# Heads turned inside the value projection, sums between the output halves, and eight light row chunks made during the late attention

### What does this kernel compute?

```python
# per core: x [4096, 1024]; mod = silu(c) @ wmod -> sa, ca, ga, sb, cb, gb
h = layernorm(x) * (1 + ca) + sa
cross, diag, extra = exp(clip(h @ k1.T + p1)), exp(clip(h @ k2.T)), exp(clip(h @ k3.T))   # 16 heads
values = h @ value_weight                                   # [4096, 16 * 64]
num = cumsum(cross * values) * p2e * extra + values * diag
den = cumsum(cross) * p2e * extra + diag
x = x + ga * ((num / den) @ output_weight)

h = layernorm(x) * (1 + cb) + sb
light = gelu(rms_norm(h) @ light_w1 + b1) @ light_w2 + b2   # 1024 -> 512 -> 1024, all rows
s = h @ routing_token                                       # 50 steps of coordinate descent, top 1024 rows
heavy = gelu(rms_norm(h[top]) @ heavy_w1 + b1) @ heavy_w2 + b2   # 1024 -> 4096 -> 1024
y = x + gb * (light + scatter(heavy))
```

### Which lines change?

In attention slots after the first two, the heads of the chunk before are turned between the sixth and the last two of the eight steps of the value projection, and the cumulative sums stand between the two halves of the output projection. The second normalized rows of chunks 0 to 7 are made in attention slots 23 to 31, one a slot on each engine, through one pair of buffers (`h2`, `outbf`), spilled to `d_h`, and reloaded for the light stage. The two light matrices are cast to bfloat16 in device memory during the attention and loaded from there. The 36 routing steps ahead of the light loop follow one another, and the loop takes two steps at a place instead of three, so that the digit search starts in slot 15 instead of 10. Some semaphores are merged.

```diff
+NPRE = 8
+PRE_AT = 23
...
-    T["hl"] = (T["outbf"], T["hbf"], T["hT"], T["outT"])
+    T["hl"] = (T["hbf"], T["hT"], T["outT"], T["outbf"])
...
+    def spill(n):
+        e.wait_ge(S["hh"], n + 1)
+        e.dma_start(T["d_h"][n * 128:(n + 1) * 128, :], T["hl"][n % 4] if n >= NPRE else T["outbf"]).then_inc(S[f"sp{n % 4}"], 16)
+
+    def reload(n):
+        if n < 4:
+            done, count = (("hn_tp", NCH), ("vals", NCH), ("o_b", NCH), (f"sp{(NPRE - 1) % 4}", 16 * ((NPRE - 1) // 4 + 1)))[n]
+            e.wait_ge(S[done], count)
+        else:
+            e.wait_ge(S["l_tp"], n - 3)
+        e.wait_ge(S[f"sp{n % 4}"], 16 * (n // 4 + 1))
+        e.dma_start(T["hl"][n % 4], T["d_h"][n * 128:(n + 1) * 128, :]).then_inc(S[f"rl{n % 4}"], 16)
+
+    for n in range(NPRE):
+        spill(n)
+    for n in range(4):
+        reload(n)
...
+    for n in range(4, NPRE):
+        reload(n)
...
+    e.dma_start(T["d_lw1"], T["lw1"]).then_inc(S["cast1"], 16)
+    e.dma_start(T["d_lw2"], T["lw2"]).then_inc(S["cast1"], 16)
...
+    for n in range(NPRE):
+        inv_norm(n)
+    e.wait_ge(S["vals"], NCH)
+    e.wait_ge(S["cast1"], 96)
...
@@ ScalarE, attention slot c
             second_rstd(0)
+        if PRE_AT < c <= PRE_AT + NPRE:
+            norm_sq(c - PRE_AT - 1)
...
+        if PRE_AT < c <= PRE_AT + NPRE:
+            norm_scale(c - PRE_AT - 1)
...
@@ VectorE
-PRE_POPS = 2
-SLOT_POPS = 3
-PRE_PLACES = 3 * 2 + 4 * 3
-DIG_SLOT = -(-(3 * NITER - PRE_POPS * PRE_PLACES) // (4 * SLOT_POPS))
+PRE_POPS = 36
+SLOT_POPS = 2
+DIG_SLOT = -(-(3 * NITER - PRE_POPS) // (4 * SLOT_POPS))
...
             residual_b(c - 2)
+        if PRE_AT <= c < PRE_AT + NPRE:
+            second_scale(c - PRE_AT)
         shares_open(c)
...
             first_shift(RSTD_AT[c])
+        if PRE_AT <= c < PRE_AT + NPRE:
+            second_shift(c - PRE_AT)
...
-    for n in (3, 4, 5):
-        second_scale(n)
-        pop(PRE_POPS)
-        second_shift(n)
-        pop(PRE_POPS)
...
-    for n in (6, 7, 8, 9):
-        s = n - 6
+    for s in range(4):
         w = T["v_lw2b"][:, s * 1024:(s + 1) * 1024]
         e.tensor_tensor(w, w, T["GBb2"], ALU.mult).then_inc(S["lwf"], 1)
-        pop(PRE_POPS)
-        second_scale(n)
-        pop(PRE_POPS)
-        second_shift(n)
-        pop(PRE_POPS)
+    second_scale(NPRE + 1)
+    second_shift(NPRE + 1)
+    pop(PRE_POPS)
...
@@ TensorE, attention slot c
-        val_proj(c, 4, 8)
+        val_proj(c, 4, 6)
+        if c > 1:
+            heads_turn(c - 1)
+        val_proj(c, 6, 8)
...
-        if c > 0:
-            heads_turn(c - 1)
+            heads_turn(0)
         if c + 1 < NCH:
             turn(c + 1)
-        cumulate(c)
         if c == 1:
             e.wait_ge(S["folded"], 8)
         if c > 0:
-            out_project(c - 1)
+            out_project(c - 1, 0)
+        cumulate(c)
+        if c > 0:
+            out_project(c - 1, 1)
```

More of the change, by code:

```diff
@@ L120, in _declare @@
     d("d_h", [N, D], BF16, kind="Internal")
+    d("d_lw1", [D, DL], BF16, kind="Internal")
+    d("d_lw2", [DL, D], BF16, kind="Internal")
     d("d_hw1", [D, DH], BF16, kind="Internal")
@@ L296, in sp_program @@
     e.dma_start(T["lb2f"], T["lb2"]).then_inc(S["lb2"], 16)
-    e.dma_start(T["lists"], T["c_lists"]).then_inc(S["iota"], 16)
+    e.dma_start(T["lists"], T["c_lists"]).then_inc(S["jsh"], 16)
     e.dma_start(T["jsh"], T["c_jsh"]).then_inc(S["jsh"], 16)
[L300 to L305, removed]
+    for n in range(4, NPRE):
+        reload(n)
     for c in range(NCH):
-        if c + 8 < NCH:
+        if NPRE <= c + 8 < NCH:
             spill(c + 8)
@@ L341, in pool_program @@
         e.dma_start(T["OWb"][:, k * 2048:(k + 1) * 2048].rearrange("p (s o) -> p s o", s=2),
-                    T["OW"][k * 256:(k + 1) * 256, :].rearrange("(s p) o -> p s o", p=128)).then_inc(S[f"ow{k}"], 16)
+                    T["OW"][k * 256:(k + 1) * 256, :].rearrange("(s p) o -> p s o", p=128)).then_inc(S[f"ow{k // 2}"], 16)
     e.wait_ge(S["modf_mm"], 1)
@@ L353, in pool_program @@
         e.dma_start(T["d_hw2"][p * 1024:(p + 1) * 1024, :], T["hw2"][p * 1024:(p + 1) * 1024, :]).then_inc(S["cast2"], 16)
[L355 to L359, removed]
     def inv_norm(n):
@@ L368, in inv_norm @@
         e.tensor_tensor(T["knc"][:, j:j + 1], T["n2g"][:, j:j + 1], T["kcol"][:, 3:4], ALU.pow).then_inc(S["kn"], 1)
-    inv_norm(0)
+    for n in range(NPRE):
+        inv_norm(n)
+    e.wait_ge(S["vals"], NCH)
+    e.wait_ge(S["cast1"], 96)
+    e.dma_start(T["v_lw1b"].rearrange("p (s o) -> p s o", s=8),
+                T["d_lw1"].rearrange("(s p) o -> p s o", p=128)).then_inc(S["lw1"], 16)
+    e.dma_start(T["v_lw2b"].rearrange("p (s o) -> p s o", s=4),
+                T["d_lw2"].rearrange("(s p) o -> p s o", p=128)).then_inc(S["lw2"], 16)
     e.wait_ge(S["car"], NCH - 1)
@@ L374, in pool_program @@
     e.dma_start(T["usqb"], T["c_usq"][:, 128:256]).then_inc(S["usq"], 16)
-    for n in range(1, 9):
-        inv_norm(n)
-    for n in range(9, NCH):
+    for n in range(NPRE, NCH):
         inv_norm(n)
@@ L383, in pool_program @@
                     e.wait_ge(S[f"y{k}"], 16 * (p + 1))
-                e.wait_ge(S["cast1"], 64)
+                e.wait_ge(S["cast1"], 96)
                 e.dma_start(T["v_hw1b"][:, p * 8192:(p + 1) * 8192].rearrange("p (s o) -> p s o", s=8),
@@ L484, in second_var @@
             e.wait_ge(S["sq2"], c)
-        if c >= NCH - 2:
-            e.wait_ge(S["hn_tp"], NCH)
-        e.activation(T["jkA"] if c < NCH - 2 else T["hbf"], xrow(T, c), AF.Square, bias=T["nm"][:, c:c + 1],
+        if c == PRE_AT - 2:
+            e.wait_ge(S["ln_sq"], NCH - NBN)
+        e.activation(T["jkA"] if c < PRE_AT - 2 else T["jkB"], xrow(T, c), AF.Square, bias=T["nm"][:, c:c + 1],
                      accum_out=T["vc"][:, c:c + 1]).then_inc(S["sq2"], 1)
@@ L513, in norm_sq @@
         if n == 0:
[L514 to L522, removed]
+            e.wait_ge(S["sq2"], PRE_AT - 2)
+        if 1 <= n < NPRE:
+            e.wait_ge(S[f"sp{(n - 1) % 4}"], 16 * ((n - 1) // 4 + 1))
+        if n >= NPRE:
             e.wait_ge(S[f"sp{n % 4}"], 16 * (n // 4))
             e.wait_ge(S["l_tp"], n - 3)
-        e.activation(T["hl"][n % 4], T["h2t"][j], AF.Square, scale=1.0 / 32.0,
+        tile = T["h2t"][j] if n >= NPRE else T["h2"]
+        row = T["hl"][n % 4] if n >= NPRE else T["outbf"]
+        e.activation(row, tile, AF.Square, scale=1.0 / 32.0,
                      accum_out=T["n2c"][:, j:j + 1]).then_inc(S["n2"], 1)
@@ L531, in norm_scale @@
         e.wait_ge(S["n2"], n + 1)
-        e.activation(T["hl"][n % 4], T["h2t"][j], AF.Identity,
+        tile = T["h2t"][j] if n >= NPRE else T["h2"]
+        row = T["hl"][n % 4] if n >= NPRE else T["outbf"]
+        e.activation(row, tile, AF.Identity,
                      scale=T["knc"][:, j:j + 1]).then_inc(S["hh"], 1)
@@ L574, in act_program @@
     second_var(NCH - 2)
-    norm_sq(0)
     second_var(NCH - 1)
     second_rstd(1)
-    norm_scale(0)
     e.wait_ge(S["s1"], NCH)
@@ L581, in act_program @@
     e.activation(T["GBb2"], T["h2x"], AF.Copy, scale=2.0).then_inc(S["gb_ev"], 1)
-    norm_sq(1)
     e.wait_ge(S["es_in"], 1)
@@ L585, in act_program @@
     e.wait_ge(S["es"], 1)
-    e.wait_ge(S["s1"], NCH)
     for q in range(4):
@@ L607, in act_program @@
     e.wait_ge(S["lg"], 16)
[L608 to L619, removed]
+    for c in range(4):
+        stage_h(c)
     light_gelu(0, 0)
     light_gelu(0, 1)
-    norm_sq(6)
-    norm_scale(5)
     stage_h(4)
     light_gelu(0, 2)
-    norm_sq(7)
-    norm_scale(6)
     stage_h(5)
@@ L630, in act_program @@
     norm_sq(8)
-    norm_scale(7)
     stage_h(6)
@@ L674, in routing_dve @@
     e.tensor_scalar(T["vv"], T["es"], T["pTOT"][:, 0:1], None, ALU.min).then_inc(S["rt_own"], own.up())
-    e.wait_ge(S["jsh"], 16)
+    e.wait_ge(S["jsh"], 32)
     for r in range(NDIG):
@@ L717, in routing_dve @@
     e.tensor_copy(T["slot_i32"], T["tF"]).then_inc(S["rt_own"], own.up())
-    e.wait_ge(S["iota"], 16)
     e.wait_ge(S["rt_own"], own.n)
@@ L896, in out_gain @@
             w = T["OWb"][:, s * 1024:(s + 1) * 1024]
-            e.wait_ge(S[f"ow{s // 2}"], 16)
+            e.wait_ge(S[f"ow{s // 4}"], 32)
             e.scalar_tensor_tensor(w, w, 2.0, T["v_GAb"], ALU.mult, ALU.mult).then_inc(S["folded"], 1)
@@ L1010, in second_scale @@
     def second_scale(n):
-        h = T["h2t"][n % 2]
-        if n == 1:
+        h = T["h2t"][n % 2] if n >= NPRE else T["h2"]
+        if n == 0:
+            e.wait_ge(S["sbr"], 1)
+        if n == NPRE + 1:
             e.wait_ge(S["gb_ev"], 1)
-        if n >= 2:
+        if 1 <= n <= NPRE:
+            e.wait_ge(S["hh"], n)
+        if n > NPRE:
             e.wait_ge(S["hh"], n - 1)
@@ L1068, in dve_program @@
     score(NCH - 2)
-    second_scale(0)
-    second_shift(0)
+    second_scale(NPRE)
+    second_shift(NPRE)
     residual_a(NCH - 1)
@@ L1074, in dve_program @@
     score(NCH - 1)
-    second_scale(1)
```

(20 more changed lines are left out.)

### What did one profiled run look like?

One profiled execution on the slowest core, in us unless ns is written; L12 is line 12 of the kernel. 1 busy time (PEld: TensorE's weight loads), 2 busy tenths in 40 slices (PEclk: granted clock), 3 DMA queues, 4 the chain that ended last, 5 costly groups with the idle time before them and its releaser, 6 DMA issues.

```text
span 938.6 us, 15200 instructions; the slowest of 8 cores (934.0 to 938.6 us)
## 1 busy us (share of the span) xinstructions
PE 751.0 (80%) x4600; PEld 375.9 (40%) x4674; DVE 508.1 (54%) x1361; ACT 417.6 (44%) x800; POOL 89.4 (10%) x142
## 2 busy tenths in 40 slices
PE   0744688989999999996147686779979999999995
PEld 0722344545555555553023232234334444444442
DVE  3346757777787787787677888887330020100010
ACT  1212246767787875555465545467113400133000
POOL 6111000010000000002111111111202000100001
PEclk9998889999999999999578989899979999999998
DMA  8999992279999991006102365546694002300113
GB/s 171 171 207 207 231 173 71 88 180 113 113 114 113 112 113 26 2 2 105 42 34 81 126 198 191 191 139 227 216 277 163 1 2 44 45 2 1 20 25 45
DMA packets 32977, 102.78 MB, mean 110 GB/s; under 512 B 5377, under 2 KB 6657, under 8 KB 32386
## 3 DMA queue, kind: packets, MB, share of 16 engines
q0 software_dynamic: 17728, 58.99, 40.0%
q1 hardware_dynamic: 14978, 42.80, 12.9%
q10 hardware_dynamic: 192, 0.02, 0.0%
HBM read 108.34 MB, written 46.14 MB: 165 GB/s over the span
## 4 chain that ended last, share of the span: by engine, by line
PE 59%; DVE 14%; issue 13%; ACT 5%; DMA 5%; POOL 1%; DVEq 1%; another core or an unknown queue 1%; ACTq 0%; POOLq 0%
PE pX L1388 6%; PE pCR L1388 6%; PE pVA L1214 6%; PE pX L1256 6%; PE pVB L1216 6%; PE pCR L1256 6%; DMA WVb<-WV 5%; PE pCB L1404 3%; PE pVB L1404 3%; PE pVA L1403 3%; PE pCA L1403 3%; ACT ob L505 3%; DVE p1s L659 1%; PE pT L1186 1%; DVE h2x L1017 1%
## 5 line engine op out<-in xcount | busy, mean ns | idle before, releaser
L1216 PE MATMUL pVB<-WVb,hT 128*128 128x512 bf16 x256 | 99.4, 388 | 0.5 <-issue 0.3
L1214 PE MATMUL pVA<-WVb,hT 128*128 128x512 bf16 x252 | 98.5, 391 | 0.4 <-DVE big L1001 0.3
L1256 PE MATMUL pX<-OWb,ob 128*128 128x512 bf16 x256 | 62.0, 386 | 14.7 <-DVE OWb L898 14.1
L1388 PE MATMUL pX<-OWb,x 128*128 128x512 bf16 x251 | 61.7, 386 | 2.0 <-DVE OWb L1141 1.6
L1151 DVE TENSOR_TENSOR h<-pVA,Rb 128x512 f32<-128x512 f32 x4 | 2.8, 692 | 109.0 <-PE pVB L1406 109.0
L1388 PE MATMUL pCR<-OWb,x 128*128 128x512 bf16 x249 | 60.9, 384 | 0.4
L1256 PE MATMUL pCR<-OWb,ob 128*128 128x512 bf16 x256 | 60.5, 379 | 0.0
L647 ACT ACTIVATE WVb<-pX,hcol 128x512 bf16<-128x512 f32 x16 | 11.0, 687 | 98.1 <-PE pX L1388 98.1
L505 ACT ACTIVATE ob<-pX,bvF 128x128 bf16<-128x128 f32 x128 | 36.5, 368 | 37.3 <-PE pX L1242 37.3
L1256 PEld LDWEIGHTS pX<-OWb,ob 128*128 128x128 bf16 x256 | 25.1, 99 | 45.9 <-issue 16.8
L956 DVE SCALAR_TENSOR_TENSOR big<-x,nm,Rb 128x1024 bf16<-128x1024 f32 x32 | 40.9, 1277 | 0.6 <-DVE nm L938 0.4
(11 more groups left out here) (335 smaller groups left out, 1795.9 us busy)
## 6 DMA issues: line engine op xcount, KB each, us to landing
x<-x_in SPq DMA_DIRECT2D x32, 512.0 KB, 12.4
d_hw<-hw POOLq DMA_DIRECT2D x8, 2048.0 KB, 89.2
y<-x SPq DMA_DIRECT2D x32, 512.0 KB, 5.0
x<-d_hw POOLq DMA_DIRECT2D x8, 2048.0 KB, 14.2
x<-wmod POOLq DMA_DIRECT2D x24, 512.0 KB, 52.4
d_h<-ob SPq DMA_DIRECT2D x16, 256.0 KB, 2.3
WVb<-WV POOLq DMA_DIRECT2D x4, 512.0 KB, 40.1
OWb<-OW POOLq DMA_DIRECT2D x4, 512.0 KB, 71.1
```

Of the source, the lines that this page charges most:

```text
L1214: e.matmul(T["pVA"], T["hT"][:, j * 128:(j + 1) * 128], T["WVb"][:, j * 1024: j * 1024 + 512], start=(j == 0), stop=(j == 7))
L1216: m = e.matmul(T["pVB"], T["hT"][:, j * 128:(j + 1) * 128], T["WVb"][:, j * 1024 + 512: (j + 1) * 1024], start=(j == 0), stop=(j == 7))
L1256: m = e.matmul(T[bank], T["outT"][:, j * 128:(j + 1) * 128], T["OWb"][:, j * 1024 + half * 512: j * 1024 + half * 512 + 512], start=(j == ...
L1388: m = e.matmul(T["w1ps"][b % 2], T["v_hw1b"][:, at: at + 128], T["hTg"][j][:, s * 512:(s + 1) * 512], start=(s == 0), stop=(s == 7))
```

### How long did it take before?

| | |
|---|---|
| median of 3 runs | 945.97 us (945.32 to 947.58) |
| profiled execution, its time | 940.45 us |
| profiled execution, its span | 938.6 us (cores 934.0 to 938.6) |
| PE busy | 751.0 us (80%) |
| PEld busy | 375.9 us (40%) |
| DVE busy | 508.1 us (54%) |
| ACT busy | 417.6 us (44%) |
| POOL busy | 89.4 us (10%) |

### What was predicted before the run?

The prediction took TensorE to set the attention's pace. Net 5 us there (12 gained, 7 lost), 30 from the passage and 5 from moved routing steps made 40 us off 946: 906 us, range 890 to 926.

### What happened to the run time?

Change in run time: +3.2%.

The changed kernel takes 975.17 us (974.51 to 977.54, 4 runs) against 945.64 us before: ratio 1.0322, 95% interval 1.0295 to 1.035. It is slower by 29.5 us where 40 us less was forecast. The profiled execution took 974.51 us, its slowest core 972.9 us. That is 34.3 us above the 938.6 us of the profile before, since that one was of an execution 5 us faster than its median.

A forecast was written before the change was run, and what follows sets the result against it.

The forecast's parts named there:

- the last eight attention slots: Late attention: VectorE gets a scale and a shift, 1.28 us each; slots some 0.9 us longer, 7 us lost in all.
- with 2.6 us more and the waits on its own results it needs about 11 us: Late attention slots: VectorE, busy about 7.9 us of a slot, would need about 11 us with scale and shift added.
- The reverse sentence of the prediction: Slower case: late slots 3 us longer each, spilled rows late, routing holding gathers: 24, 10, 10 us; 950 us; slower 0.04.
- The stall in the ordinary slots: Attention, TensorE: first output half covers the 0.56 us wait before the sums; about 21 undisturbed slots give 12 us.
- The passage: From attention to the light matrices: the loop over chunks starts near 467 us, not 497, saving 30 us.
- TensorE would have its first group ready by then: Passage: TensorE's first group is ready when the loop starts near 467 us; rows come back from memory in time.
- The light loop: Loop over light chunks: its vector work stays; one-hot routing steps move to slots where VectorE has room, 5 us saved.

### Why was the prediction wrong?

**The main cause: two in-order engines in a closed round.** The prediction charged each of the last eight attention slots only the added VectorE work, 0.9 us. Slot 23 takes 1.4 us more and each of the seven behind it 8 us or more, 59 us in all, and that is more than everything the change gains. VectorE's scale of the next light chunk waits for ScalarE's scaled copy of the last one, since both use one buffer; that copy stands at the very end of ScalarE's slot; and ScalarE's slot can begin only with the gates that VectorE computes at the end of its own slot, behind that scale. So the 7.9 us from ScalarE's exponentials to the scale and the 10.2 us from the scale to the next exponentials add up to 18.1 us, and VectorE shows a wait of 7.34 us ahead of each scale. Two runs broke this and left the work as it was: with the scale moved to the end of VectorE's slot the kernel took 949.7 us, and with ScalarE's squares and scaled copy moved to the end of the slot before, VectorE and TensorE untouched, 952.0 us, instead of 975.2 us. With TensorE's old order and the buffer's round left in it took 981.9 us, so the new order isn't what makes those slots long. Opening the round gave back 19 to 23 of the 59 us; what keeps the rest is told below. A second buffer in place of the single one was not tried.

The Trainium skill, "PSUM — Partial Sum Buffer", section "Engine vs sequencer instructions", says that ScalarE, VectorE and GpSimd take their instructions strictly first in, first out. The trace agrees: VectorE stood 7.34 us at the scale, though what stands behind it, the head sums' small operations, needed nothing from it.

**The step that failed** is "with 2.6 us more and the waits on its own results it needs about 11 us": a slot was priced by the busy time of its fullest engine. The busy time was right (VectorE 10.25 us a slot against 7.9 us before, 10.5 forecast). The waits were wrong: VectorE's wait for ScalarE's copy, 7.34 us in a slot, was put at nothing; which wait closes back on itself was not followed. The reverse sentence of the prediction foresaw late slots 3 us longer, but from ScalarE's squares holding the head copies, and left the buffer's wait out.

**The stall in the ordinary slots was not there to be had.** The prediction took 0.56 us off about 21 slots, 12 us, since the first output half would cover the wait of the cumulative sums. The steady slots went from 10.1 to 10.2 us, and the stretch of 23 slots ahead of the light chunks became 5.6 us longer. The 0.56 us also held a matmul of which the trace has no record; the stall was nearer 0.34 us. With the new order alone the kernel took 950.3 us against 942.4 us, and the wait had moved to the head sums (0.37 us). The sums are not only a user of VectorE's values but also the start of VectorE's next piece: past part, score, residual, gates, exponentials, head sums. With the sums alone moved behind the first output half the slots were 10.84 us long and the kernel took 965.8 us; VectorE then stood 1.53 us waiting for them. So of the two moves the later sums cost, and the earlier heads pay most of it back.

**The passage was right in kind, a little over in size.** Forecast were 30 us, though the prediction's own terms (the score's exponential at 445 us, 24 us of VectorE work, the loop at 497 us before) give 28. Measured from the last exponentials of the attention, VectorE was done with its work ahead of the loop 27.6 us earlier, and the first residual add came 25.2 us earlier. The step that failed here is that TensorE would have its first group ready by then: VectorE waited 5.05 us for it, 2.35 us before. The light loop gave 8.0 us where 5 were forecast. TensorE's waits in the passage are for ScalarE's copies and not for reloaded rows or cast matrices. The end is 2.3 us later: with routing ending nearer the last light slot, TensorE waits 2.11 and 0.64 us for gathered rows, where it waited for none before.

**What stays when both rounds are opened.** With ScalarE's norm early, TensorE's order as before and scale and shift ahead of the weighted values, the kernel took 946.2 us against 940.7 us beside it. Its eight slots are 36 us above those of the kernel before. One takes 11.8 us at a granted clock of 1.00, on every core, so the added work itself costs about 1.7 us a slot, an estimate of 13 us in eight, where the prediction had 0.9 us a slot. Some 12 us are one wait of 13.66 us for a spilled row. The other 11 us lie in slots of 13.5 to 14.2 us at a clock of 0.87 to 0.88. That the clock itself costs such time is seen in the run with ScalarE's norm alone moved: two neighbouring slots with the same work took 12.7 us at 1.00 and 14.3 us at 0.87, and VectorE's wait for TensorE's values grew by the same 1.6 us. The prediction had neither the clock nor the spill as a cost of these slots. Whether a kernel without those two would beat the one before was not tried.

### What carries over to other kernels?

Before work is moved into another engine's idle time, follow each new wait once round the loop: if engine A waits for the last thing in B's slot, and B's first thing waits for the last of A's, the slot is the sum of both and not the larger one. A single buffer shared by producer and consumer can do this to work that would fit by busy time, and then the place of the release in the consumer's program matters as much as its length. A stall that one engine shows is worth its length only if what is put before it starts nothing that another engine waits for.

### What did the runs show of the hardware that was not expected?

A stall can cost twice. In a long slot of the changed kernel TensorE stood 5.36 us, and the eight matmuls of the output half behind it took 3.62 us, where the first half had taken 1.89 us ahead of the stall; the granted clock of these slots is 0.81 to 0.91 where it was 1.00. So it moves between its two levels, 2.4 and 1.2 GHz, within the slot. There the slower matmuls ended before VectorE came to their results; in the run with ScalarE's norm alone moved, a slot of 14.3 us at a clock of 0.87 stands beside one of 12.7 us at 1.00 with the same work. The Trainium skill, "Advanced Engine Details and Errata", section "Clock Domains", says that the array's clock is gated to 1.2 GHz when idle; the trace agrees.

A 256 KB store of a row chunk lands in 2.2 us as a rule (median of the changed kernel's spills). Issued at 357.65 us in the run with both rounds opened, while the large matrices were still being cast in memory (DMA share 0.98 in the slot before), it landed 22.1 us later, and ScalarE went on at 379.78 us. The next two stores, issued when the casts were done, landed in 2.0 us. In the changed kernel, with its long slots, ScalarE waited at most 1.55 us for a store. The Trainium skill, "DMA: Bandwidth & Descriptors", section "Issuing engines are not separate DMA queues", says that transfers of SyncE and GpSimd run on the same 16 DMA engines and interleave; the trace agrees that they get in each other's way, 22.1 us against 2.0 us. In the changed kernel the casts of the small matrices stand ahead of the large ones, and the stretch of full DMA ends later than in the kernel before: from 360 to 370 us the share is 1.02, where it was 0.01. That the added casts alone do this was not tried.
